# Attention of a transformer layer: a separate order of work for each engine, and other kinds for some score units

## The chip, the cores and the metric

The kernel runs on one core of a Trainium2 chip. A core has TensorE (PE, matrix products into PSUM; PEld is its loading of weights), VectorE (DVE), ScalarE (ACT, exponentials among others), GpSimd (POOL) and SyncE (SP, which issues DMA transfers and computes nothing). The engines run on their own and meet only at semaphores. The metric is the device time of one execution in microseconds; lower is better.

## What is computed

```python
def attention(x, Wq, bq, Wk, bk, Wv, bv, Wo, bo):      # B, S, D, H = 2, 2048, 512, 16; HD = 32
    q, k, v = proj(Wq, bq), proj(Wk, bk), proj(Wv, bv)  # [b, h, s, HD]
    scores = einsum('bhqd,bhkd->bhqk', q, k) / sqrt(HD) + alibi_bias
    scores = where(causal, scores, min)
    ctx = einsum('bhqk,bhkd->bhqd', softmax(scores), v)
    return ctx.reshape(b, s, d) @ Wo + bo

xn = layernorm(x)
out = x + attention(xn, ...) + moe(xn, ...)             # moe: 8 experts, top 2, F_E = 256, times SCALE
```

All is float32. The 32 pairs of batch and head are 32 passes through the same body; they are called heads here, n = 0 to 31.

## The kernel before

The program projects x to q, k and v (which go to HBM), attends head by head, and then projects the context and runs the experts. The change lies in the attention alone, in `attend`.

**Precision.** A product with single-pass operands (float32r) keeps part of the mantissa, so q, k, v and the probabilities are split into a high and a low part. `q_st` and `k_st` stack the parts along the contraction, with rows for the bias and for the maxima of the rows.

**Units.** One head has 34 score units (`S_UNITS`, NS = 34), each up to 512 query columns wide, over the causal triangle. There are 10 units with a block on the diagonal that VectorE must mask before ScalarE may read them. Each unit u passes these tokens:

- S: TensorE computes the scores into one of three banks (L1516); VectorE masks, where there is a diagonal (L1280); ScalarE takes the exponential, to `probs_hi` (L1207, not for kind W) and in full (L1208).
- L or D: the low part, probabilities minus `probs_hi`, by GpSimd (L1173, kind P) or by VectorE (L1267, kind Q, which reads the bank). A unit of kind W (whole) has no low part.
- V: TensorE multiplies the values: for P and Q with `probs_hi` and `probs_lo` (L1535, L1536), for W once in float32 (L1532, two records each).

The row maxima of the NEXT head are computed beside this: 40 tokens M (L1500 on TensorE, L1256 or L1259 on VectorE, three banks), then X, the fold over the parts (L1263), then W, a transposition on TensorE (L1505) that VectorE casts and splits into `m_rows` (L1287, L1288). SyncE writes them into the rows of the maxima in `q_st` with two small transfers (L1086, 8 KB each). O is the end of a block of 512 queries: ScalarE takes the sums out of PSUM (L1214), VectorE adds (L1294), SyncE stores (L1091, L1092).

**Order.** One string, `ORDER`, holds all tokens of a head; `attend_order()` makes the list `ATTEND` from it, and every engine walks this one list and acts on the letters that concern it. `BACK` says how many tokens at the start of a head belong to the head before (V 8, L 4, O 1). `KIND` gives the kind of each unit: 25 P, 5 W, 4 Q. The last head (n = 31) has a list of its own, `LAST_ATTEND`. What the engines do is in program order; a token waits at its semaphores, and so does all that stands behind it on the engine.

**The boundary between heads.** TensorE starts a head with two waits: for the two small writes of the maxima (`m_placed`), and for the stacks of the head after it (`st_loaded`), whose maxima it is about to compute:

```python
pe.wait_ge(m_placed, 32 * (n + 1))
if maxima:
    pe.wait_ge(st_loaded[r1], 16 * ST_DMAS * st_round)
```

**SyncE.** It walks the list too, and acts on O and W. After the store of O with u = 1 it issues the loads for head n + 2 into the slot of head n - 1 (three slots): six transfers of 256 KB and one of 16 KB for the stacks (L1079), one of 768 KB for the values (L1075), and two of 128 KB for the experts' weights (L1123). All go through one queue, q1, as the small writes do, which are issued at W, so behind these loads.

Of the kernel before, what the change touches and what calls it, by code (L numbers as in the profile page):

```python
# [29 lines left out]
ACT = mybir.ActivationFunctionType  # L30
# [3 lines left out]
P = 128  # L34
B, S, D, H = 2, 2048, 512, 16
# [8 lines left out]
CH = 512  # L44
# [36 lines left out]
NS = len(S_UNITS)  # L81
# [4 lines left out]
NM = len(M_UNITS)  # L86
# [3 lines left out]
def s_diagonals(u):  # L90

    return [at for qc, kt, q0, w, at in S_UNITS[u] if q0 == kt * P]
# [16 lines left out]
def m_diagonal(m):  # L109
# [8 lines left out]

KIND = "PPWPPPPPPWPPPPQPPPWPPQPQPPWPPWQPPP"

ORDER = ("SMMMVVVMVMMVLSSMVMLLSMVMMVOVSLMSMVSLSMLMLVSMSMVSLMLMLVMMOVSMSSVMMSVMVMDOSLMVLLSVSMVSVMSMVSMMVSMVMSLD"
         "LVSLMLLVMDLSMVSMMSSVMSVLSVXWVSLVLLDSOVSVLLS")
BACK = {'V': 8, 'L': 4, 'O': 1}
HEADS_RING = 3
P_RING = 9

# [5 lines left out]
S_BANK = [u % S_BUFS for u in range(NS - 1)] + [1]  # L136


def attend_order():

    units = {"S": list(range(NS)), "M": list(range(NM)), "V": list(range(NS)), "X": [0], "W": [0],
             "L": [u for u in range(NS) if KIND[u] == "P"], "D": [u for u in range(NS) if KIND[u] == "Q"],
             "O": list(range(S // CH))}
    order, seen = [], collections.Counter()
    for kind in ORDER:
        at = seen[kind] - BACK.get(kind, 0)
        order.append((kind, units[kind][at], int(at < 0)))
        seen[kind] += 1
    assert all(seen[kind] == len(units[kind]) for kind in units)
    return order  # L150


ATTEND = attend_order()

LAST_KIND = "".join("PW"[u in LAST_WHOLE] for u in range(NS))
LAST_LAG = 4


def last_order():

    waiting = {k: [(k, u, 1) for u in range(n)] for k, n in (("V", 0), ("L", 0), ("O", 0))}
    for kind, u, back in ATTEND:
        if back:
            waiting[kind].append((kind, u, 1))
    waiting["V"] += [("V", u, 0) for u in range(NS)]
    waiting["L"] += [("L", u, 0) for u in range(NS) if LAST_KIND[u] == "P"]
    waiting["O"] += [("O", u, 0) for u in range(S // CH)]
    due = [2] + [u + LAST_LAG + 3 for u in LAST_UNIT]
    order, late = [], BACK["V"]
    for u in range(NS + LAST_LAG + 4):  # L170
        if u < NS:
            order.append(("S", u, 0))
        while waiting["L"] and (waiting["L"][0][2] or waiting["L"][0][1] < u):
            order.append(waiting["L"].pop(0))
        if u >= NS:
            order += waiting["L"]
            waiting["L"] = []

        for _ in range(2):
            if waiting["V"] and (waiting["V"][0][2] or waiting["V"][0][1] <= u - LAST_LAG):  # L180
                order.append(waiting["V"].pop(0))
        if waiting["O"] and due[0] <= u:
            order.append(waiting["O"].pop(0))
            due.pop(0)
    assert not any(waiting.values())
    return order


LAST_ATTEND = last_order()
LOOPS = (NH - 2) // HEADS_RING  # L190
assert LOOPS * HEADS_RING == NH - 2

# [1 line left out]
def is_last(n):  # L194
    return isinstance(n, int) and n == NH - 1
# [796 lines left out]
def attend(nc, sb, ps, sem, t):  # L992
# [15 lines left out]
    with ExitStack() as ctx:  # L1008
# [64 lines left out]
        def _(sp):  # L1073
# [22 lines left out]

            def step_n(n, r, load_ahead=True, before=True, then=None):
                maxima = not is_last(n)
                for kind, u, back in ATTEND if maxima else LAST_ATTEND:
                    if kind == "O" and (before or not back):  # L1100
                        store_context(n - back, u)

                    if kind == "O" and u == 1:
                        if load_ahead:
                            if before:
                                sp.wait_ge(pv_done, PV_START + NS * n)
                            else:
# [61 lines left out]
        @block.gpsimd  # L1169
        def _(pool):  # L1170
            def low_part(n, u):
                pool.wait_ge(p_ready, NS * n + u + 1)
                nc.gpsimd.tensor_tensor(*low_operands(u), ALU.subtract).then_inc(lo_ready_pool, 1)  # L1173

            def step_n(n, before=True):
                for kind, u, back in LAST_ATTEND if is_last(n) else ATTEND:
                    if kind == "L" and (before or not back):
                        low_part(n - back, u)
                    if is_last(n) and (kind, u) == ("S", 24):
                        split_wo()  # L1180

            def split_wo():
                pool.wait_ge(wo_hi_ready, G)
                nc.gpsimd.tensor_tensor(t["wo_lo"], t["wo_raw"], t["wo_hi"].bitcast(F32), ALU.subtract).then_inc(wo_lo_ready, 1)

            step_n(0, before=False)
            with nc.gpsimd.Fori(0, LOOPS) as i:
                for k in range(1, HEADS_RING + 1):
                    step_n(HEADS_RING * i + k)
            step_n(NH - 1)  # L1190

        @block.scalar
        def _(act):
            for p in range(2):
                act.sem_inc(ctx_stored[p], 32)
            act.sem_inc(o_added, 2)
            def weights(n, u):

                if s_diagonals(u):
                    act.wait_ge(s_masked, masked_count(n, u))  # L1200
                else:
                    act.wait_ge(s_ready, NS * n + u + 1)
                act.wait_ge(pv_done, PV_START + NS * n + u - units_between(u) + 1)
                scores = s_ps[:, S_BANK[u]]
                kind = kinds(n)[u]
                if kind != "W":
                    nc.scalar.activation(probs_hi[:, P_SLOT[u]], scores, ACT.Exp, scale=SCALE)  # L1207
                nc.scalar.activation(scores if kind == "Q" else probs[:, P_SLOT[u]], scores, ACT.Exp,  # L1208
                                     scale=SCALE).then_inc(p_ready, 1)

            def take_sums(n, qc):
                act.wait_ge(pv_done, PV_START + NS * n + LAST_UNIT[qc] + 1)
# [12 lines left out]
            def step_n(n, before=True):  # L1225
                for kind, u, back in LAST_ATTEND if is_last(n) else ATTEND:
                    if kind == "S":
                        weights(n, u)
                    if kind == "O" and (before or not back):
                        take_sums(n - back, u)  # L1230
                    if is_last(n) and kind == "S" and u == 6:
                        share_weights()
                    if is_last(n) and kind == "S" and u == 31:
                        act.wait_ge(ctx_ready, 1)
                        nc.scalar.activation(hi_first, sums_first, ACT.Copy).then_inc(hi_ready, 1)
                    if is_last(n) and kind == "S" and 10 <= u < 10 + 2 * G and u % 2:
                        high_wo((u - 10) // 2)

            step_n(0, before=False)
            with nc.scalar.Fori(1, NH - 1) as n:  # L1240
                step_n(n)
            step_n(NH - 1)

        @block.vector
        def _(dve):
            step = Links(dve, dve_step)
            V = nc.vector
# [197 lines left out]
            def step_n(n, before=True):  # L1445
                maxima = not is_last(n)
                pieces = None if maxima else place_tokens()
                for kind, u, back in ATTEND if maxima else LAST_ATTEND:
                    if back and not before:
                        continue  # L1450
                    if kind == "S":
# [40 lines left out]
        def _(pe):  # L1492
# [68 lines left out]
            def step_n(n, r, v_round, st_round=None, before=True):  # L1561
# [2 lines left out]
                pe.wait_ge(m_placed, 32 * (n + 1))  # L1564
                if maxima:
                    pe.wait_ge(st_loaded[r1], 16 * ST_DMAS * st_round)
                for kind, u, back in ATTEND if maxima else LAST_ATTEND:
                    if not maxima and (kind, u) == ("S", 9):
                        count_tokens()
                    if not maxima and (kind, u) == ("S", 27):  # L1570
# [611 lines left out]
```

## Time and profile before

| | |
|---|---|
| runs | 1968.24, 1972.61, 1977.61 us; median 1972.61 |
| the profiled execution, its span | 1970.9 us |
| busy over the span | TensorE 96%, ScalarE 71%, VectorE 76%, GpSimd 70% |
| 406.0 to 1439.5 us, 29 heads | TensorE 98%, ScalarE 93%, VectorE 89%, GpSimd 88% |

Times inside the trace are microseconds from the start of the span. A matmul's duration overlaps that of the next one, so the distance between starts tells what one costs, and a busy TensorE is not one at its peak. A bracket at the end of a row of the timeline tells how long the engine was idle ahead of it, and what ended that. The time from head to head is read at an instruction that comes once per head.

### The profile page before, as it was taken

The page shows a single profiled execution, that of the slowest core. Times are in us where ns is not written, and L with a number is a line of the kernel's source. Part 1 is how long each engine was busy: PE and PEld are TensorE (multiplying, and loading weights), DVE is VectorE, ACT ScalarE, POOL GpSimd, SP SyncE. Part 2 cuts the span into 40 slices and gives each one's busy share as a digit, 9 for nine tenths or more (in the row PEclk, how much of TensorE's full clock was granted, in tenths as well). Part 3 has the DMA queues.
Part 4 walks back from the last instruction along what each step waited for, and adds up shares of the span by engine and source line. Part 5 has one row for each costly group of instructions (what it writes and reads, how often), then busy time and mean ns, then how long its engine had stood idle before and what let it go on. Part 6 is the DMA issues. An engine that isn't in the chain of part 4 may idle for free. (4 is left out here: it accounts for less than half of the span.)

```text
span 1970.9 us, 39142 instructions
## 1 busy us (share of the span) xinstructions
PE 1897.6 (96%) x8656; PEld 1425.0 (72%) x8657; DVE 1501.2 (76%) x3466; ACT 1400.8 (71%) x2728; POOL 1372.3 (70%) x1183
## 2 busy tenths in 40 slices
PE   6999999999999999999999999999998989999997
PEld 5787777676767777777677776776756767887876
DVE  6454566888989989899899898898966965666654
ACT  4333322998999989999999899998973335555554
POOL 4111113898988989889889898898948846666664
PEclk9999999999999999999999999999999999999998
DMA  8577758242242432423324224243226766656554
GB/s 268 193 260 258 272 179 283 75 114 64 73 104 61 97 80 63 113 62 81 96 62 108 69 71 106 61 96 81 62 72 183 252 197 118 104 103 104 104 99 66
DMA packets 119241, 242.13 MB, mean 123 GB/s; under 512 B 17632, under 2 KB 54368, under 8 KB 112896
## 3 DMA queue, kind: packets, MB, share of 16 engines
q1 hardware_dynamic: 101120, 205.84, 36.0%
q0 software_dynamic: 18080, 35.81, 10.3%
q8 instruction: 18, 0.29, 0.1%
q14 instruction: 23, 0.19, 0.0%
HBM read 139.28 MB, written 104.21 MB: 124 GB/s over the span
## 5 line engine op out<-in xcount | busy, mean ns | idle before, releaser
L1173 POOL TENSOR_TENSOR probs_lo<-probs,probs_hi 128x512 fp32r<-128x512 f32 x781 | 984.1, 1291 | 158.6 <-ACT probs L1208 156.7
L1207 ACT ACTIVATE probs_hi<-s_ps 128x512 fp32r<-128x512 f32 x905 | 602.0, 665 | 84.3 <-DVE s_ps L1280 80.2
L1208 ACT ACTIVATE probs<-s_ps 128x512 f32<-128x512 f32 x964 | 613.3, 670 | 9.8 <-DVE s_ps L1280 6.4
L1259 DVE TENSOR_REDUCE m_part<-m_ps 128x1 f32<-128x512 f32 x744 | 491.1, 685 | 9.5 <-PE m_ps L1500 5.9
L1516 PE MATMUL s_ps<-q_st,k_st 100*128 100x512 f32 (+3 forms) x880 | 327.9, 413 | 16.5 <-ACT probs L1208 11.8
L1500 PE MATMUL m_ps<-k_st,q_st 98*128 98x512 f32 (+2 forms) x840 | 282.0, 377 | 0.3 <-DVE m_part L1256 0.3
L1535 PE MATMUL o_ps<-probs_hi,v_split 128*96 128x512 f32 (+3 forms) x720 | 266.8, 380 | 1.7 <-POOL probs_lo L1173 1.7
L1536 PE MATMUL o_ps<-probs_lo,v_split 128*96 128x512 f32 (+3 forms) x720 | 259.2, 363 | 0.0
L1256 DVE CUSTOM_DVE_ANT_0 m_ps<-m_ps,mask_row 128x128 f32<-128x128 f32 x496 | 242.0, 498 | 22.5 <-PE m_ps L1500 16.3
L1516 PEld LDWEIGHTS s_ps<-q_st,k_st 100*128 100x128 f32 x880 | 161.5, 190 | 103.0 <-ACT probs L1208 37.9
L621 POOL TENSOR_TENSOR v_rows<-v_raw,v_rows 128x512 fp32r<-128x512 f32 x32 | 41.2, 1291 | 229.4 <-ACT v_rows L677 229.4
L1500 PEld LDWEIGHTS m_ps<-k_st,q_st 98*128 98x128 f32 x840 | 156.8, 190 | 51.1 <-issue 10.2
L1954 POOL DMA_INDIRECT out<-y,tile_rows x71 | 122.5, 1726 | 79.4 <-DMA out<-y,tile_rows 61.9
L1516 PE MATMUL s_ps<-q_last,k_last 100*128 100x512 f32 (+3 forms) x400 | 144.6, 402 | 4.7 <-ACT probs L1208 4.7
L1536 PEld LDWEIGHTS o_ps<-probs_lo,v_split 128*96 128x96 f32 x720 | 117.7, 164 | 37.2 <-issue 5.6
L1535 PEld LDWEIGHTS o_ps<-probs_hi,v_split 128*96 128x96 f32 x720 | 117.5, 163 | 28.8 <-issue 8.7
L1532 PE MATMUL o_ps<-probs,v_split 128*96 128x512 f32 (+3 forms) x320 | 136.3, 521 | 0.0
L1500 PE MATMUL m_ps<-k_last,q_last 98*128 98x512 f32 (+3 forms) x400 | 133.5, 374 | 0.0
L1535 PE MATMUL o_ps<-probs_hi,v_last 128*96 128x512 f32 (+3 forms) x340 | 125.8, 379 | 0.0
L1280 DVE TENSOR_TENSOR s_ps<-s_ps,consts 128x256 f32<-128x256 f32 (+1 forms) x320 | 116.6, 382 | 11.3 <-PE s_ps L1516 8.7
L1267 DVE TENSOR_TENSOR probs_lo<-s_ps,probs_hi 128x512 fp32r<-128x512 f32 x124 | 85.4, 689 | 50.5 <-ACT s_ps L1208 43.7
L1536 PE MATMUL o_ps<-probs_lo,v_last 128*96 128x512 f32 (+3 forms) x340 | 122.8, 364 | 0.0
(236 smaller groups left out, 3658.2 us busy)
## 6 DMA issues: line engine op xcount, KB each, us to landing
v_d<-v_rows SPq DMA_DIRECT2D x7, 3072.0 KB, 9.4
v_split<-v_d SPq DMA_DIRECT2D x22, 768.0 KB, 8.5
k_st<-k_hi_d SPq DMA_DIRECT2D x44, 256.0 KB
q_st<-q_hi_d SPq DMA_DIRECT2D x44, 256.0 KB
xn_d<-xs SPq DMA_DIRECT2D x8, 1024.0 KB, 11.7
q_hi_d<-qk_hi SPq DMA_DIRECT2D x32, 256.0 KB, 8.0
q_lo_d<-qk_lo SPq DMA_DIRECT2D x32, 256.0 KB, 7.9
k_hi_d<-qk_hi SPq DMA_DIRECT2D x32, 256.0 KB, 3.5
```

What stands on the lines that cost most here:

```text
L1173: nc.gpsimd.tensor_tensor(*low_operands(u), ALU.subtract).then_inc(lo_ready_pool, 1)
L1207: nc.scalar.activation(probs_hi[:, P_SLOT[u]], scores, ACT.Exp, scale=SCALE)
L1208: nc.scalar.activation(scores if kind == "Q" else probs[:, P_SLOT[u]], scores, ACT.Exp, scale=SCALE).then_inc(p_ready, 1)
L1256: V.tensor_tensor_reduce(scores, scores, mask_row[:, M_WIDE - w:], 1.0, NEG, ALU.add, ALU.max, top).then_inc(m_taken, 1)
L1259: V.tensor_reduce(top, scores, AX.X, ALU.max).then_inc(m_taken, 1)
L1280: V.tensor_tensor(blocks, blocks, t["consts"][:, 2:3, :].to_broadcast([P, len(at), P]), ALU.add).then_inc(s_masked, 1)
L1500: nc.tensor.matmul(m_ps[:, m % M_BUFS, 0:w], q_st[r][0:ROW_MAX, qt * P:(qt + 1) * P], k_st[r][0:ROW_MAX, k0:k0 + w], start=True, stop=True ...
L1516: last = nc.tensor.matmul(s_ps[:, S_BANK[u], at:at + w], k_st[r][0:ROWS, kt * P:(kt + 1) * P], q_st[r][0:ROWS, q0:q0 + w], start=True, sto ...
L1532: last = nc.tensor.matmul(dst, values.bitcast(F32), probs[here], start=(kt == 0), stop=True, skip_group_check=True)
L1535: nc.tensor.matmul(dst, values, probs_hi[here], start=(kt == 0), stop=True, skip_group_check=True)
L1536: last = nc.tensor.matmul(dst, values, probs_lo[here], start=False, stop=True, skip_group_check=True)
L1954: nc.gpsimd.indirect_dma_start(out=out, out_offset=bass.IndirectOffsetOnAxis(ap=rows[:, r:r + 1], axis=0), in_=y[:, p, :], in_offset=None, ...
```

## The change

`ORDER` becomes `ORDERS`, one string each for TensorE, ScalarE, VectorE and GpSimd. `attend_order(engine)` makes a list for each; an engine's string holds only its own letters. SyncE walks VectorE's list. `BACK` is per engine: V 7 on TensorE, L 4 on GpSimd, O 1 on ScalarE and O 2 on VectorE. `KIND` now has 26 P, 3 W (units 1, 3, 26 in place of 2, 9, 18, 26, 29) and 5 Q (7, 9, 13, 21, 30 in place of 14, 21, 23, 30). In the list of the last head the tokens left over from the head before are those of the new lists, at slightly other places.

```diff
-KIND = "PPWPPPPPPWPPPPQPPPWPPQPQPPWPPWQPPP"
-ORDER = ("SMMMVVVMVMMVLSSMVMLLSMVMMVOVSLMSMVSLSMLMLVSMSMVSLMLMLVMMOVSMSSVMMSVMVMDOSLMVLLSVSMVSVMSMVSMMVSMVMSLD"
...
-BACK = {'V': 8, 'L': 4, 'O': 1}
+KIND = "PWPWPPPQPQPPPQPPPPPPPQPPPPWPPPQPPP"
+ORDERS = {"PE": ("MVMVMSMVSMSVMMSMVSVMSVSMSMVSVMMMSVVSSVMMMVSMVMSVMSMVMSVMVSSMMSVMMSVVSMMSMVMSMVSVVMMSVSMSMVMSMVSMSMVS"
...
+BACK = {("PE", "V"): 7, ("ACT", "O"): 1, ("DVE", "O"): 2, ("POOL", "L"): 4}
-    for kind in ORDER:
-        at = seen[kind] - BACK.get(kind, 0)
+    for kind in ORDERS[engine]:
+        at = seen[kind] - BACK.get((engine, kind), 0)
-ATTEND = attend_order()
+ATTEND = {engine: attend_order(engine) for engine in ORDERS}
             def step_n(n, r, load_ahead=True, before=True, then=None):
-                for kind, u, back in ATTEND if maxima else LAST_ATTEND:
+                for kind, u, back in (ATTEND if maxima else LAST_ATTEND)["DVE"]:
                     if kind == "O" and (before or not back):
                         store_context(n - back, u)
```

VectorE, the last third of head 0 (the loop's body has the same order), before: L1294 is the sum of O (first that of O0, then O1), L1267 a low part by VectorE (first D14), L1280 a mask, L1256 and L1259 are maxima, whose 14 last follow O1.

```order
L1294 TENSOR_TENSOR high_sums<-o_ps,high_sums 32x512
L1259 TENSOR_REDUCE m_part<-m_ps 128x1 x2
L1256 ISA m_ps,m_part<-m_ps,mask_row 128x512
L1256 ISA m_part 128x1
L1259 TENSOR_REDUCE m_part<-m_ps 128x1 x2
L1267 TENSOR_TENSOR probs_lo<-s_ps,probs_hi 128x512
L1294 TENSOR_TENSOR high_sums<-o_ps,high_sums 32x512
L1259 TENSOR_REDUCE m_part<-m_ps 128x1
L1280 TENSOR_TENSOR s_ps<-s_ps,consts 128x128
L1256 ISA m_ps,m_part<-m_ps,mask_row 128x128
L1256 ISA m_part 128x1
```

The same engine in the changed kernel, whose lines are two higher: from the low part D21 and the sum of O1 to the fold of the maxima (L1265) and the cast (L1289).

```order
L1269 TENSOR_TENSOR probs_lo<-s_ps,probs_hi 128x512
L1296 TENSOR_TENSOR high_sums<-o_ps,high_sums 32x512
L1261 TENSOR_REDUCE m_part<-m_ps 128x1 x3
L1258 ISA m_ps,m_part<-m_ps,mask_row 128x384
L1258 ISA m_part 128x1
L1261 TENSOR_REDUCE m_part<-m_ps 128x1 x3
L1258 ISA m_ps,m_part<-m_ps,mask_row 128x512
L1258 ISA m_part 128x1
L1265 TENSOR_REDUCE m_max<-m_part 128x16
L1289 CAST m_rows<-m_ps 16x128
```

The sum of O1 moved from behind maximum 25 to behind maximum 31 (of 0 to 39), and with it SyncE's store and its ten loads: eight maxima are left between them and the fold.

TensorE at the end of a head before: the transposition W (L1505), then the products V22 to V25 and the scores S30 to S33 by turns, up to the end of the body.

```order
L1505 MATMUL m_ps<-consts,m_max 16x128
L1535 MATMUL o_ps<-probs_hi,v_split 96x512
L1536 MATMUL o_ps<-probs_lo,v_split 96x512
L1516 MATMUL s_ps<-q_st,k_st 128x512
L1535 MATMUL o_ps<-probs_hi,v_split 96x512
L1536 MATMUL o_ps<-probs_lo,v_split 96x512
L1516 MATMUL s_ps<-q_st,k_st 128x512
L1535 MATMUL o_ps<-probs_hi,v_split 96x512
L1536 MATMUL o_ps<-probs_lo,v_split 96x512
L1516 MATMUL s_ps<-q_st,k_st 128x512
```

In the changed kernel the same place holds W (L1507), V24, S32, V25, the whole unit V26 and S33, and that is the end of the body.

```order
L1507 MATMUL m_ps<-consts,m_max 16x128
L1537 MATMUL o_ps<-probs_hi,v_split 96x512
L1538 MATMUL o_ps<-probs_lo,v_split 96x512
L1518 MATMUL s_ps<-q_st,k_st 128x512
L1537 MATMUL o_ps<-probs_hi,v_split 96x512
L1538 MATMUL o_ps<-probs_lo,v_split 96x512
L1534 MATMUL o_ps<-probs,v_split 96x512
L1518 MATMUL s_ps<-q_st,k_st 128x128
L1518 MATMUL s_ps<-q_st,k_st 128x384
```

V22, V23, S30 and S31 moved from behind W to ahead of it, and V26 came behind it. The next head begins with M0 V27 M1 V28 M2 S0 in place of S0 M0 M1 M2 V26 V27 V28.

## Rows read from the trace of the kernel before

**Rows 1.** One line's instances (L1287), and the timeline of VectorE at 406.

```profile
L1287 DVE CAST m_rows<-m_ps x31: 278/279/280, 368.3 to 1439.5; 16x128 fp32r<-16x128 f32 x31
...
406.00 0.28 DVE L1287 CAST m_rows<-m_ps 16x128 fp32r<-16x128 f32 x1 [0.47 <-PE m_ps L1505]
```

**Rows 2.** Busy time by stage: stretch, length, engines, clock, DMA share, GB/s.

```profile
406.00:1439.50 1033.50, 1018.20 (x4671) 737.14 (x4670) 916.91 (x2234) 959.65 (x1944) 913.64 (x726) 1.00 0.33 82
```

**Rows 3.** Timeline at a boundary between heads: start us, us, engine, instruction, idle before.

```profile
833.75 0.28 PE L1505 MATMUL m_ps<-consts,m_max 128*16 128x128 f32 x1
...
834.16 0.28 DVE L1287 CAST m_rows<-m_ps 16x128 fp32r<-16x128 f32 x1 [0.46 <-PE m_ps L1505]
...
834.78 1.17 SPq L1086 DMA_DIRECT2D q_last<-m_rows  x2
...
837.09 0.55 PE L1516 MATMUL s_ps<-q_st,k_st 100*128 100x128 f32 x2 [0.47 <-ACT probs L1208]
...
837.48 0.41 PE L1516 MATMUL s_ps<-q_last,k_last 100*128 100x512 f32 x1
```

**Rows 4.** Timeline of TensorE inside a head, a split and a whole unit.

```profile
809.51 0.40 PE L1535 MATMUL o_ps<-probs_hi,v_split 128*96 128x512 f32 x1
...
809.98 0.40 PE L1516 MATMUL s_ps<-q_st,k_st 100*128 100x512 f32 x1
...
812.26 1.05 PE L1532 MATMUL o_ps<-probs,v_split 128*96 128x512 f32 x2
812.74 0.85 PE L1516 MATMUL s_ps<-q_st,k_st 100*128 100x128 f32 x2
813.43 0.39 PE L1500 MATMUL m_ps<-k_last,q_last 98*128 98x512 f32 x1
```

**Rows 5.** Timeline of VectorE and SyncE at O1 of the same head.

```profile
822.03 0.69 DVE L1294 TENSOR_TENSOR high_sums<-o_ps,high_sums 32x512 f32<-32x512 f32 x1
...
824.10 0.35 SPq L1079 DMA_DIRECT2D k_st<-k_hi_d  x1
...
828.61 0.35 SPq L1123 DMA_DIRECT2D gu_raw<-in_up_w  x1
```

**Rows 6.** DMA from 760 to 1000 (first row), from 824 to 837: KB, us to landing.

```profile
gu_raw<-in_up_w SPq DMA_DIRECT2D x6, 128.0 KB, 7.8
...
DMA packets 806, 2.66 MB, mean 205 GB/s; under 512 B 193, under 2 KB 481, under 8 KB 612
...
q_last<-m_rows SPq DMA_DIRECT2D x2, 8.0 KB, 2.0
```

**Rows 7.** Timeline of VectorE ahead of the mark.

```profile
830.80 1.88 DVE L1259 TENSOR_REDUCE m_part<-m_ps 128x1 f32<-128x512 f32 x3
...
832.64 0.70 DVE L1256 CUSTOM_DVE_ANT_0 m_ps<-m_ps,mask_row 128x512 f32<-128x512 f32 x1
```

**Rows 8.** The first head: SyncE and TensorE (timeline), one DMA issue.

```profile
362.37 0.35 SPq L1075 DMA_DIRECT2D v_last<-v_d  x1
...
v_last<-v_d SPq DMA_DIRECT2D x1, 768.0 KB, 10.8
...
368.95 1.16 SPq L1086 DMA_DIRECT2D q_st<-m_rows  x2
...
373.71 0.50 PE L1516 MATMUL s_ps<-q_st,k_st 100*128 100x512 f32 x1 [1.78 <-DMA q_st<-m_rows]
```

**Rows 9.** Behind attention: TensorE after two long gaps, and stretches with their clock.

```profile
1508.69 1.65 PE L1829 MATMUL out_ps<-wo_hi,ctx_hi 128*128 128x512 f32 x3 [4.87 <-ACT ctx_hi L1735]
...
1508.70:1511.00 2.30, 2.30 (x6) 1.82 (x7) 2.30 (x3) 0.89 (x1) 1.79 (x2) 0.50 0.89 311
1511.00:1513.40 2.40, 2.40 (x9) 1.90 (x8) 2.40 (x4) 0.01 (x1) 1.99 (x2) 0.66 0.60 199
...
1603.36 0.90 PE L2089 MATMUL xt_ps<-consts,xg 128*128 128x128 f32 x3 [6.01 <-DMA xg<-xn_d,tile_rows]
1603.30:1606.00 2.70, 2.23 (x9) 1.46 (x9) 0.69 (x1) 0.60 (x1) 0.71 (x1) 0.50 0.21 74
```

More of the change, by code:

```diff
@@ L116 @@
 LAST_UNIT = [max(u for u in range(NS) for part in S_UNITS[u] if part[0] == qc) for qc in range(S // CH)]
-KIND = "PPWPPPPPPWPPPPQPPPWPPQPQPPWPPWQPPP"
-ORDER = ("SMMMVVVMVMMVLSSMVMLLSMVMMVOVSLMSMVSLSMLMLVSMSMVSLMLMLVMMOVSMSSVMMSVMVMDOSLMVLLSVSMVSVMSMVSMMVSMVMSLD"
-         "LVSLMLLVMDLSMVSMMSSVMSVLSVXWVSLVLLDSOVSVLLS")
-BACK = {'V': 8, 'L': 4, 'O': 1}
+KIND = "PWPWPPPQPQPPPQPPPPPPPQPPPPWPPPQPPP"
+ORDERS = {"PE": ("MVMVMSMVSMSVMMSMVSVMSVSMSMVSVMMMSVVSSVMMMVSMVMSVMSMVMSVMVSSMMSVMMSVVSMMSMVMSMVSVVMMSVSMSMVMSMVSMSMVS"
+              "VVSWVSVVS"),
+          "ACT": ("SSSSSSOSSSSOSSSSSSOSSSSSSSSSSSSSSSSOSS"),
+          "DVE": ("MMMSMSMMSOMMMMSMSOMDMMDMMMMOMMDMMMSMSMMMSMMMMMDOMMMMMMMMXWDSS"),
+          "POOL": ("LLLLLLLLLLLLLLLLLLLLLLLLLL"),}
+BACK = {("PE", "V"): 7, ("ACT", "O"): 1, ("DVE", "O"): 2, ("POOL", "L"): 4}
 HEADS_RING = 3
@@ L136, with attend_order @@
 S_BANK = [u % S_BUFS for u in range(NS - 1)] + [1]
[L139 to L143, printed above, removed]
+def attend_order(engine):
+    units = {"S": [u for u in range(NS) if engine != "DVE" or s_diagonals(u)], "M": list(range(NM)), "V": list(range(NS)),
+             "X": [0], "W": [0], "L": [u for u in range(NS) if KIND[u] == "P"],
+             "D": [u for u in range(NS) if KIND[u] == "Q"], "O": list(range(S // CH))}
     order, seen = [], collections.Counter()
-    for kind in ORDER:
-        at = seen[kind] - BACK.get(kind, 0)
+    for kind in ORDERS[engine]:
+        at = seen[kind] - BACK.get((engine, kind), 0)
         order.append((kind, units[kind][at], int(at < 0)))
         seen[kind] += 1
-    assert all(seen[kind] == len(units[kind]) for kind in units)
+    assert all(seen[kind] == len(units[kind]) for kind in seen)
     return order
-ATTEND = attend_order()
+ATTEND = {engine: attend_order(engine) for engine in ORDERS}
 LAST_KIND = "".join("PW"[u in LAST_WHOLE] for u in range(NS))
@@ L159, in last_order @@
 def last_order():
[L161 to L164, printed above, removed]
+    waiting = {k: sorted({(k, u, 1) for order in ATTEND.values() for kind, u, back in order if kind == k and back})
+               for k in "VLDO"}
+    due = [*range(3 - len(waiting["O"]), 3)] + [u + LAST_LAG + 3 for u in LAST_UNIT]
     waiting["V"] += [("V", u, 0) for u in range(NS)]
@@ L167, in last_order @@
     waiting["O"] += [("O", u, 0) for u in range(S // CH)]
-    due = [2] + [u + LAST_LAG + 3 for u in LAST_UNIT]
-    order, late = [], BACK["V"]
+    order = waiting["D"]
     for u in range(NS + LAST_LAG + 4):
@@ L184, in last_order @@
             due.pop(0)
-    assert not any(waiting.values())
+    assert not any(waiting[kind] for kind in "VLO")
     return order
-LAST_ATTEND = last_order()
+LAST_ORDER = last_order()
+LAST_ATTEND = {engine: [token for token in LAST_ORDER if not token[2] or token in ATTEND[engine]] for engine in ORDERS}
 LOOPS = (NH - 2) // HEADS_RING
@@ L1175, in step_n @@
             def step_n(n, before=True):
-                for kind, u, back in LAST_ATTEND if is_last(n) else ATTEND:
+                for kind, u, back in (LAST_ATTEND if is_last(n) else ATTEND)["POOL"]:
                     if kind == "L" and (before or not back):
@@ L1225, in step_n @@
             def step_n(n, before=True):
-                for kind, u, back in LAST_ATTEND if is_last(n) else ATTEND:
+                for kind, u, back in (LAST_ATTEND if is_last(n) else ATTEND)["ACT"]:
                     if kind == "S":
@@ L1447, in step_n @@
                 pieces = None if maxima else place_tokens()
-                for kind, u, back in ATTEND if maxima else LAST_ATTEND:
+                for kind, u, back in (ATTEND if maxima else LAST_ATTEND)["DVE"]:
                     if back and not before:
@@ L1566, in step_n @@
                     pe.wait_ge(st_loaded[r1], 16 * ST_DMAS * st_round)
-                for kind, u, back in ATTEND if maxima else LAST_ATTEND:
+                for kind, u, back in (ATTEND if maxima else LAST_ATTEND)["PE"]:
                     if not maxima and (kind, u) == ("S", 9):
```

## The prediction, written before the changed kernel was run

> **What bounds the kernel now.** I read first how long one head lasts. The cast of the row maxima (L1287) runs once per head; I call its start the mark of a head. From the mark at 406.00 to the last one at 1439.5 there are 29 heads [rows 1], 35.64 us each. The first head, from 368.3 to 406.00, took 37.7. Over that stretch TensorE is 98% busy, ScalarE 93%, VectorE 89% and GpSimd 88% [rows 2]; TensorE's figure contains overlap, so next I read one boundary between heads row by row.
>
> The reader is to see a ring there [rows 3]. TensorE transposes the maxima at 833.75 (token W), the mark follows 0.41 us later at 834.16, SyncE issues the two small writes of the maxima into q_st at 834.78, and the first matmul of the next head starts at 837.48, 3.32 us after the mark. TensorE's loop body begins with a wait for these writes (`m_placed`) and for the next head's loads (`st_loaded`), so nothing of the new head can start before. From 837.48 to the next mark 32.15 us pass (the interval less 3.32), nearly all of them TensorE work. A head is therefore 3.3 us from mark to restart, plus TensorE's work from restart to the next W, plus 0.41. ScalarE has a little slack; it hides inside this ring.
>
> **The change, part by part.**
>
> *Kinds of units.* Two units fewer are whole. A whole unit takes TensorE 0.88 us: from its first record at 812.26 to 813.43 there are 1.17 us, of which the score pair behind it (128 and 384 columns, 512 in all) has 0.29. A split unit of the same width takes 0.47, from 809.51 to 809.98 [rows 4]. TensorE saves 2 x 0.41 = 0.82 us per head. ScalarE gets two more exponentials of 0.49 us (959.65 us busy over 1944 instructions [rows 2]), so its work rises from 33.1 to 34.1 us a head, GpSimd one more low part, VectorE one more. None of these passes the length of head that follows below, so they cost nothing in it.
>
> *TensorE's order.* Behind W stood V22 S30 V23 S31 V24 S32 V25 S33; now V24 S32 V25 V26 S33 (the order in the section on the change shows it). The old tail is W 0.09 + four products 1.88 + three scores 0.69 + the pair 0.29 = 2.95 us, the new one 0.09 + 0.94 + 0.88 + 0.23 + 0.29 = 2.43 us. So 0.52 us of work moves from behind the mark, where it covered the latency of the small writes, to ahead of it. Work from restart to mark: 32.15 + 0.52 - 0.82 = 31.85 us.
>
> *The moved loads.* This is the term that decides. SyncE walks VectorE's order, and at token O1 it stores a part of the context and then issues the loads of the head after next: six of 256 KB, a bias row, 768 KB of values, two of 128 KB of expert weights. O1 waits for VectorE's sum. Before, that sum ran at 822.03, the first load was issued at 824.10, 10.06 us ahead of the mark, and the last at 828.61 [rows 5]; such a last one takes 7.8 us to land (median of six heads), to 836.4, 2.25 us after the mark, and the small writes issued behind it landed 2.0 us after their issue, just behind [rows 6]. The loads thus end right before they would hurt anybody. Now O1 stands behind maximum 31 and D21 on VectorE; between it and the fold are eight maxima in place of fourteen. Latest case: VectorE goes through these eight without a pause. Three reductions took 1.88 us less the overlap, 0.60 each; six of them 3.6, the diagonal one of 384 columns 0.6, and from the last one to the mark 1.52 (832.64 to 834.16) [rows 7]. Sum 5.7 us. The old distance from the end of the O1 sum (822.72) to the mark is 11.4, so the shift is at most 5.7 us. Earliest case: VectorE keeps up with TensorE. There nine products of 0.47, nine scores and eight maxima of 0.23 (half the 0.47 of a split unit) and maximum 31 itself stand ahead of W, 8.2 us. The reduction ends some 0.8 us into that, D21 and the sum take 0.69 each, and 0.41 lie between W and mark: the O1 sum ends 6.4 us ahead of the mark, a shift of 5.0. I take 5.4, nearer to the late case, since D21 waits for ScalarE, which is fuller now. Then the first load is issued 4.65 us ahead of the mark and the last one lands at 2.25 + 5.4 = 7.65 us after it.
>
> Do the small writes come behind them? The first head answers: its queue held one more load of 768 KB. The values issued at 362.37 landed after 10.8 us, at 373.2; the small writes were issued from 368.95 on, and TensorE, which waited for them by the trace, started at 373.71, 5.38 us after the mark instead of 3.3 [rows 8]. The head was 37.7 us long instead of 35.6: the delay went into the head one for one. From the landing of the last load to the restart there are 373.71 - 373.2 = 0.5 us, 0.6 with the rounding of both: 7.65 + 0.6 = 8.25 us after the mark, against 3.3. The loads of k and q themselves, which TensorE also awaits, land about 2.3 us before the last one, earlier than the small writes.
>
> Length of a head: 8.25 + 31.85 = 40.1 us, 4.5 more than 35.64.
>
> *The clock.* TensorE's work behind W ends with S33, which waits for ScalarE's unit 31; at 837.09 it did so already [rows 3], 2.9 us after the mark. From there to 8.25 TensorE idles about 5 us in every head. The nearest rows are two gaps outside attention: after 4.87 us of idle the granted clock was 0.50 (1.2 GHz) from 1508.7 to 1511.0 and 0.66 on average in the 2.4 us behind that, so about 3.9 us of work ran at half clock; after 6.01 us of idle it was again 0.50 in the 2.7 us that followed [rows 9]. At half clock 3.9 us of work lose 1.95 us. TensorE is what the ring waits for at that place, so the loss is whole. The shorter gaps inside attention lowered nothing: the clock was 1.00 over the whole stretch [rows 2]. I take 1.95; bounds 0 and 2.4.
> The Trainium skill, page TensorE: Matmul & The Clock Gate, section Part 1: The HAM clock gate, says that TensorE falls back to 1.2 GHz after idling and recovers by working; by that rule every head pays, and the two rows agree.
>
> *Sum.* Per head 4.5 + 1.95 = 6.45 us. It applies to the 30 intervals between the 31 marks: 194 us. Behind the last mark and in the last head the order hardly changes, and I cost it at nothing. The profiled span is 1970.9 us, the median of the runs 1972.6; 1972.6 + 194 = 2166 us.
>
> **The rivals.**
>
> *Loads late, clock stays full.* Everything as above, but the idle stretch does not lower the clock, or lowers it only within the idle. 30 x 4.5 = 135 us: 2108 us. For it: the gap may shrink to 4 us when S33 is late. Against it: both rows with gaps of that size.
>
> *Small writes pass the loads.* If the writes were interleaved with the loads, the restart would wait for the last load of k and q alone, at about 5.4 + 0.2 = 5.6 us. A head of 5.6 + 31.85 = 37.4: +1.8, 30 x 1.8 = 54 us, 2027 us. The first head speaks against it.
>
> *The loads stream faster and end in time; the change is faster.* One mechanism, at the same boundary: the 2.66 MB of the window moved at a mean of 205 GB/s over its 13 us, gaps included [rows 6]. If the ten loads, now issued next to a mark where the other queues are quiet, were through within 7 us of the first issue, the last would land by 2.4 us after the mark and the restart would stay at 3.3. Then a head is 3.3 + 31.85 = 35.15 us, and if the new order also removes the half microsecond that TensorE waits elsewhere (ScalarE's stalls behind the masks), 34.65: 30 x 1.0 = 30 us less, 1943 us. The point from which it decides is that 7 us; every microsecond beyond costs 30 us. Against it: both measured trains of loads took 12 us or more from first issue to last landing.
> The Trainium skill, page DMA: Bandwidth & Descriptors, section Specifications, gives a fabric ceiling of 435 GB/s; at that rate 2.66 MB would take 6.1 us and this rival would hold, with 1943 us. The window's own mean, 205 GB/s, does not agree, and I go by the row.
>
> *More stalls.* With separate orders and only three score banks, ScalarE may wait for the masks or TensorE for the low parts 1 us more per head: +30 us, 2196 us. That the kinds or orders don't take effect is excluded: the listing shows the moved instructions.
>
> **How the numbers follow.** Late loads with the clock loss 0.62 (2166, and 2196 with more stalls among it), late loads at full clock 0.20 (2108), writes that pass 0.08 (2027), faster streaming 0.10, of which 0.07 reaches more than 0.5% below (1943) and 0.03 is lost in stalls and ends within 0.5%. Half a percent, 10 us, is about what a measurement of this kernel can tell from no change. The range reaches from late loads at full clock with the smaller shift (2108 - 12, rounded down) to the clock loss at its bound of 2.4 us with 1 us of stalls (2166 + 14 + 30 + 9 for the largest shift): 2090 to 2220. Faster 0.07, same 0.03, slower 0.90.
>
> **What would show it.** Marks 42 us apart, 40 if the clock stays; the first k_st load issued 4 to 5 us ahead of the mark; a wait of TensorE for q_st<-m_rows of about 5 us in each head; the small writes landing about 7 us after their issue instead of 2; a granted clock clearly below 1.00 in the stretch of attention; whole products down to three per head; ScalarE idle behind the boundary, not at the masks. I am wrong if the marks are 35 us apart or less (loads through in time), if the wait names k or q loads and is 2 us, or if the O1 sum stands much more than 6.5 us ahead of the mark.

## The result and the profile after

The changed kernel takes 2173.1 us (median; 2168.1 to 2173.6), against 1970.9 us for the kernel before measured beside it. The ratio is 1.10, 95% interval 1.099 to 1.104: 10% slower. The forecast was 2166 us, range 2090 to 2220.

The page of the changed kernel: every engine is busy for a smaller share of a longer span.

```profile
span 2171.6 us, 39427 instructions
PE 1933.8 (89%) x8656; PEld 1490.0 (69%) x8657; DVE 1516.5 (70%) x3497; ACT 1422.2 (65%) x2790; POOL 1407.2 (65%) x1214
PEclk9999998899899989988998999899899999999999
```

The marks (first and last of 31) and a stretch from 405 us to the last of them, columns as in [rows 1, 2]:

```profile
L1289 DVE CAST m_rows<-m_ps x31: 278/279/282, 367.1 to 1645.9; 16x128 fp32r<-16x128 f32 x31
...
405.00:1645.90 1240.90, 1064.16 (x4700) 805.25 (x4699) 937.89 (x2273) 985.19 (x2015) 953.36 (x759) 0.91 0.28 70
```

Thirty intervals of (1645.9 - 367.1) / 30 = 42.63 us, against (1439.5 - 368.3) / 30 = 35.71 before: +6.9 us per head, 208 us in all. Ahead of the first and behind the last mark the program became 7 us shorter (span 2171.6 less 1645.9 plus 367.1, against 1970.9 less 1439.5 plus 368.3). The mean granted clock in the stretch fell from 1.00 [rows 2] to 0.91.

One boundary in the timeline, the counterpart of [rows 3, 5]. The reader is to see four distances: the sum of O1 (745.32) to the mark (752.12), the first load (747.39) to the mark, the mark to the restart (760.63), and how long a pair of products takes behind the restart.

```profile
745.32 0.69 DVE L1296 TENSOR_TENSOR high_sums<-o_ps,high_sums 32x512 f32<-32x512 f32 x1
...
747.39 0.35 SPq L1081 DMA_DIRECT2D k_last<-k_hi_d  x1
...
751.90 0.35 SPq L1125 DMA_DIRECT2D gu_raw<-in_up_w  x1
...
752.12 0.28 DVE L1289 CAST m_rows<-m_ps 16x128 fp32r<-16x128 f32 x1 [0.85 <-PE m_ps L1507]
...
752.74 1.16 SPq L1088 DMA_DIRECT2D q_st<-m_rows  x2
...
753.91 0.55 PE L1518 MATMUL s_ps<-q_st,k_st 100*128 100x128 f32 x2
...
760.63 0.45 PE L1502 MATMUL m_ps<-k_last,q_last 98*128 98x128 f32 x1 [6.16 <-DMA q_st<-m_rows]
760.87 0.68 PE L1537 MATMUL o_ps<-probs_hi,v_split 128*96 128x512 f32 x1
761.35 0.63 PE L1538 MATMUL o_ps<-probs_lo,v_split 128*96 128x512 f32 x1
761.78 0.41 PE L1502 MATMUL m_ps<-k_last,q_last 98*128 98x256 f32 x1
```

The first load is issued 4.73 us ahead of the mark (10.06 before). The restart comes 8.51 us behind it (3.32 before), after 6.16 us of idle that ended with the small writes. The pair of products from 760.87 to 761.78 takes 0.91 us, twice the 0.47 of [rows 4].

From 749 to 758 us the core's transfer engines are busy all the time (the columns are those of [rows 2]: the share of the transfer engines is 1.00, at 250 GB/s):

```profile
749.00:758.00 9.00, 5.47 (x23) 3.33 (x21) 4.12 (x10) 7.20 (x15) 9.00 (x8) 0.91 1.00 250
```

The waits of the changed kernel (total us, times, longest), and the landing of the small writes:

```profile
PE m_ps L1502 <- DMA q_st<-m_rows: 125.3, 21, 8.0
PEld m_ps L1502 <- DMA q_st<-m_rows: 63.2, 10, 6.7
PE m_ps L1502 <- DMA q_last<-m_rows: 60.9, 10, 6.6
...
ACT probs_hi L1209 <- DVE s_ps L1282: 250.1, 31, 10.2
...
DMA to landing us min/median/max: 1.8/6.9/8.9
```

TensorE waits 186 us for the small writes in 31 boundaries (its weight loads wait beside it). ScalarE's 250 us in 31 waits for the first mask are the same stretch seen one engine later, not a second loss.

### The profile page after: what moved, and what is told of

Read it like the earlier page. It is cut to its first block and busy times, and to the rows that moved or that the text cites. A ratio compares the mean times of both kernels' runs of the same rounds, so it can differ in the third digit from the quotient of the medians.

```text
span 2171.6 us, 39427 instructions
## 1 busy us (share of the span) xinstructions
PE 1933.8 (89%) x8656; PEld 1490.0 (69%) x8657; DVE 1516.5 (70%) x3497; ACT 1422.2 (65%) x2790; POOL 1407.2 (65%) x1214
## 5 line engine op out<-in xcount | busy, mean ns | idle before, releaser
L1175 POOL TENSOR_TENSOR probs_lo<-probs,probs_hi 128x512 fp32r<-128x512 f32 x812 | 1020.3, 1290 | 327.7 <-ACT probs L1210 324.9
L1209 ACT ACTIVATE probs_hi<-s_ps 128x512 fp32r<-128x512 f32 x967 | 646.2, 668 | 252.6 <-DVE s_ps L1282 250.1
L1502 PE MATMUL m_ps<-k_st,q_st 98*128 98x512 f32 (+2 forms) x840 | 307.1, 400 | 123.3 <-DMA q_st<-m_rows 62.1
L1502 PEld LDWEIGHTS m_ps<-k_st,q_st 98*128 98x128 f32 x840 | 168.5, 204 | 181.4 <-issue 63.3
L1537 PE MATMUL o_ps<-probs_hi,v_split 128*96 128x512 f32 (+3 forms) x741 | 286.8, 395 | 1.7 <-POOL probs_lo L1175 1.7
L1538 PE MATMUL o_ps<-probs_lo,v_split 128*96 128x512 f32 (+3 forms) x741 | 285.9, 387 | 0.0
L1502 PE MATMUL m_ps<-k_last,q_last 98*128 98x512 f32 (+3 forms) x400 | 145.6, 398 | 63.2 <-DMA q_st<-m_rows 63.2
L1502 PEld LDWEIGHTS m_ps<-k_last,q_last 98*128 98x128 f32 x400 | 80.0, 204 | 90.2 <-issue 65.4
L1538 PE MATMUL o_ps<-probs_lo,v_last 128*96 128x512 f32 (+3 forms) x350 | 135.5, 388 | 0.0
L2100 PE MATMUL h_ps<-gu_hi,ex_hi 128*128 x284 | 119.0, 419 | 0.1
```

The costliest lines, as they stand in the source:

```text
L1502: nc.tensor.matmul(m_ps[:, m % M_BUFS, 0:w], q_st[r][0:ROW_MAX, qt * P:(qt + 1) * P], k_st[r][0:ROW_MAX, k0:k0 + w], start=True, stop=True ...
L1537: nc.tensor.matmul(dst, values, probs_hi[here], start=(kt == 0), stop=True, skip_group_check=True)
L1538: last = nc.tensor.matmul(dst, values, probs_lo[here], start=False, stop=True, skip_group_check=True)
L2100: last = nc.tensor.matmul(h_ps[:, p], lhs[:, p, k], rhs, start=(k == 0 and m == 0), stop=(k == KD - 1 and m == 2))
```

## The experiments

The theory: SyncE's ten loads, moved behind a later O1, delay the two small writes of the maxima, for which TensorE waits at the start of each head; the idle stretch lowers its clock in addition. The rivals: the new orders or kinds stall the engines by themselves; the clock costs nothing; it is the loads of k and q that are awaited; it is the one queue and its order.

**Take the moved loads back, keep the rest of the change.** In SyncE's step all ten loads go behind O0; the second branch keeps only the special work of the two last heads:

```diff
-                    if kind == "O" and u == 1:
+                    if kind == "O" and u == 0:
                         if load_ahead:
...
+                        if before:
+                            load_gate_up(n)
+                    if kind == "O" and u == 1:
                         if then:
                             then()
-                        if before:
-                            load_gate_up(n)
```

> The changed kernel with one thing undone: SyncE issues the ten loads behind O0 instead of O1, some 15 us ahead of the mark. The separate orders and the new kinds stay. If the late loads are the whole loss: the last load lands ahead of the mark, the small writes land 3.1 us behind it, the restart is at 3.4 us, a head is 3.4 + 31.85 = about 35.2 us, and the time is 2173 - 30 x 7.4 = about 1950 us, at or a little below the kernel before. If the new orders themselves stall the engines (rival), the boundary is healed but the marks stay 38 us apart or more, over 2040 us. The granted clock in attention returns to 1.00.

Measured: 1958.7 us, ratio to the kernel before 0.993 (0.991 to 0.995). The marks and the small writes:

```profile
L1290 DVE CAST m_rows<-m_ps x31: 278/279/279, 369.2 to 1430.3; 16x128 fp32r<-16x128 f32 x31
...
404.60:1430.00 1025.40, 999.34 (x4670) 754.53 (x4669) 922.86 (x2262) 973.01 (x2002) 949.62 (x755) 1.00 0.32 82
...
DMA to landing us min/median/max: 1.8/1.8/1.9
```

35.37 us per head at a clock of 1.00. The whole loss is gone, with the orders and kinds of the change in place: they are not its cause. What is left of the change is a small gain.

**The late loads alone, in the kernel before.** SyncE waits for maximum 34 (below, the larger dose), or for maximum 28 (the smaller one, with 29 in place of 35):

```diff
                         if load_ahead:
+                            sp.wait_ge(m_taken, M_SLOTS * (n + 1) + 35)
                             if before:
```

> The kernel before with one part of the change alone: SyncE waits for maximum 34 to be reduced before it issues the loads, so that the first one is issued about 4.6 us ahead of the mark, as in the changed kernel; orders and kinds are those of before. If late loads are the cause: last load about 7.7 us behind the mark, restart 8.3 to 8.6, and the clock falls: a head of 8.4 + 32.15 + up to 2 = 41 to 42.5 us, the time 1971 + 30 x 5 to 7 = 2120 to 2180 us. If the loss is from the orders (rival), the time stays within 20 us of 1971.

> As the run before it, with a smaller dose: the loads wait for maximum 28, about 2 us later than in the kernel before (first one some 8 us ahead of the mark). Late loads with a queue in order: last load about 4.3 us behind the mark, restart 4.9 in place of 3.3, +1.6 us per head and no loss of clock, since the idle stretch stays near 2 us: 1971 + 48 = about 2020 us. If the loss came mainly from the clock, or if the small writes could pass the loads, this dose would cost under 15 us.

Measured: 2217.2 us (ratio 1.124, 1.121 to 1.127) and 2019.9 us (1.025, 1.022 to 1.029). Marks, stretch and landing, first of the larger dose, then of the smaller one:

```profile
L1288 DVE CAST m_rows<-m_ps x31: 278/279/281, 367.9 to 1684.9; 16x128 fp32r<-16x128 f32 x31
...
404.00:1684.90 1280.90, 1106.20 (x4711) 784.24 (x4710) 931.52 (x2251) 971.47 (x1962) 920.21 (x732) 0.90 0.27 68
...
DMA to landing us min/median/max: 1.8/7.4/8.9
```

```profile
L1288 DVE CAST m_rows<-m_ps x31: 278/279/280, 367.2 to 1482.6; 16x128 fp32r<-16x128 f32 x31
...
404.00:1482.60 1078.60, 1036.87 (x4677) 744.41 (x4676) 923.91 (x2237) 960.98 (x1947) 914.02 (x727) 0.99 0.32 79
...
DMA to landing us min/median/max: 1.8/3.0/4.4
```

The larger dose makes a head of the old kernel 43.90 us long, +8.2, which is more than the 5 to 7 expected. Averaged over the 30 heads the restart is 9.1 us behind the mark, later than the 8.3 to 8.6 expected, and the work from there to the next mark takes 34.8 us in place of 32.2: 2.6 us are lost to a clock of 0.90, where up to 2 were allowed. The first load is issued 4.2 us ahead of the mark, half a microsecond nearer than in the changed kernel, so the dose is somewhat larger than that of the change. The late loads alone are thus enough for the whole loss; how much of it the new orders and kinds make up for can't be read from this run.

The smaller dose costs 1.5 us per head (37.18), close to the 1.6 expected, but it is put together in another way. The restart moved by 1.0 us (4.5 in place of 3.5 on average) and not by 1.6. The other 0.5 us is the clock, which was expected to stay full: in 8 of the 30 heads it fell, though TensorE had idled only 1.3 to 1.8 us at the boundary. Two heads of this run, from restart to next mark, one with the fall and one without (columns as in [rows 2], the clock is the third number from the end):

```profile
596.20:630.05 33.85, 33.85 (x150) 24.32 (x151) 29.32 (x71) 29.45 (x61) 28.08 (x23) 0.95 0.27 59
634.50:666.75 32.25, 32.20 (x150) 23.53 (x151) 29.47 (x72) 29.79 (x61) 28.07 (x23) 1.00 0.28 62
```

That the time met the forecast is luck; the split did not.

**The loads early in the kernel before**, edited as in the first experiment:

> The kernel before with its loads issued behind O0, as in e1_early_loads: orders and kinds of before. It tells how much of the gain of that run over the kernel before belongs to the place of the loads. In the kernel before the last load lands 2.2 us behind the mark and the small writes at 3.1, as in e1_early_loads (3.05), so the loads did not hold them up except in the first head. Expected: 2 us from the first head and at most 0.1 us from each other one, 1966 to 1971 us, and the gain of e1_early_loads is then from the orders and the kinds. Rival: the gain is from the loads, and this one is near 1959 us too.

Measured: 1968.0 us, ratio 0.998 (0.996 to 0.999), 4 to 6 us less than the kernel before; the marks stand 35.62 us apart, and the first head no longer has its extra 2 us. Of the 13 us that the first experiment gains over the kernel before, 9 are thus from the orders and kinds.

**Keep TensorE busy while it waits.** The changed kernel with products that nobody uses:

```diff
+                if before and maxima:
+                    for _ in range(20):
+                        nc.tensor.matmul(m_ps[:, 2, :], q_st[(r - 1) % HEADS_RING][0:ROW_MAX, 0:P],
+                                         k_st[(r - 1) % HEADS_RING][0:ROW_MAX, 0:M_WIDE], start=True, stop=True)
                 pe.wait_ge(m_placed, 32 * (n + 1))
```

> The changed kernel with 20 products of 512 columns added ahead of the wait for the small writes in every head, into the bank of the maxima that is free there; their result is used by nobody. They take some 4.6 us of an idle stretch of 6.2, so they cover no time themselves. If the fall of the clock costs 1.95 us per head as in the sum: the clock in attention returns to 1.00, marks 40.6 us apart instead of 42.6, 2173 - 60 = about 2113 us. If TensorE is not what the ring waits for behind the restart, or the fall costs nothing (rival), the time stays at 2173; if the added work delays the restart, it is above.

Measured: 2127.9 us (ratio 1.079, 1.075 to 1.082). The loads are as late as in the changed kernel:

```profile
L1289 DVE CAST m_rows<-m_ps x31: 278/279/282, 369.6 to 1600.0; 16x128 fp32r<-16x128 f32 x31
...
414.00:1600.00 1186.00, 1142.47 (x5251) 868.98 (x5250) 924.97 (x2263) 974.30 (x2003) 949.83 (x755) 0.99 0.29 72
...
DMA to landing us min/median/max: 1.8/6.9/9.4
```

More work, 45 us less time. A head is 41.0 us in place of 42.6. The restart is where it was, 8.5 us behind the mark on average in both kernels; what shrank is the work from restart to next mark, from 34.1 to 32.5 us, so the 1.6 us are the clock. The expected 2 us were not reached whole, since the clock still fell in 8 of the 30 heads (33.5 us of work there). The other 22 heads need 32.1 us, just as with early loads: there the whole 2.0 us came back. The rival that the clock costs nothing is out.

**Only the stacks late.** The changed kernel with the values and the experts' weights loaded behind O0:

```diff
+                    if kind == "O" and u == 0:
...
+                            load_values(n + 2, (r + 2) % HEADS_RING)
+                        if before:
+                            load_gate_up(n)
                     if kind == "O" and u == 1:
                         if load_ahead:
-                            load(n + 2, (r + 2) % HEADS_RING)
+                            for dst, src in slot_loads(t, n + 2, (r + 2) % HEADS_RING):
+                                sp.dma_start(dst, src).then_inc(st_loaded[(r + 2) % HEADS_RING], 16)
```

> The changed kernel with the values and the experts' weights (1 MB of the 2.6) loaded behind O0, and only the stacks of k and q and the bias row (1.6 MB) left behind O1. If the volume that stands in the queue sets the delay: the last of k and q lands at about 5.1 us behind the mark as before, the small writes 0.3 later, the restart is at 5.6 in place of 8.4, the idle stretch of TensorE 3.3 us in place of 6.3; a head 37.6 us, up to 1 more for the clock: 2173 - 30 x 4.0 to 5.0 = 2025 to 2053 us. If the restart depends on the k and q loads themselves and not on the rest (rival), the time stays at 2173.

Measured: 2086.9 us (ratio 1.058, 1.054 to 1.061). The writes land 4.2 us after their issue, not 6.9, and TensorE still waits for them and not for the stacks:

```profile
L1293 DVE CAST m_rows<-m_ps x31: 277/279/282, 368.6 to 1557.9; 16x128 fp32r<-16x128 f32 x31
...
404.00:1557.90 1153.90, 1054.37 (x4690) 797.95 (x4689) 934.44 (x2270) 982.05 (x2011) 950.75 (x758) 0.94 0.30 74
...
PE m_ps L1506 <- DMA q_st<-m_rows: 68.4, 21, 3.7
```

With 1 MB less in flight the writes come 2.7 us sooner, as expected. The time is 34 us above the expected range: an idle stretch of 2.7 to 3.9 us, in place of 6, still brought the clock down in 26 of the 30 heads (0.94 on average). That cost 1.75 us a head, and I had allowed 1. A head is 39.6 us, 3.0 less than in the changed kernel.

**The small writes through another queue.** GpSimd issues them behind its last low part, and SyncE no longer does, in the changed kernel (first run) and with early loads (second run):

```diff
                     if kind == "L" and (before or not back):
                         low_part(n - back, u)
+                    if kind == "L" and u == 28 and not back and not is_last(n):
+                        pool.wait_ge(m_rows_ready, n + 2)
+                        pool.sem_inc(rows_held, 1)
+                        for dst, src in maxima_places(t, r1):
+                            nc.gpsimd.dma_start(dst, src).then_inc(m_placed_pool, 16)
```

> The changed kernel with its late loads, but with the two small writes of each head (from the second mark on the first included) issued by GpSimd through its own queue behind its last low part of the head, in place of SyncE's. It asks whether the small writes are late because they stand in the same queue as the loads, or because all queues share the transfer engines. If it is the order in one queue: the writes land some 3 to 5 us behind the mark, the restart then waits for the last load of k and q at 5.1 to 5.3 us, 3.1 us less than now, the idle stretch of TensorE shrinks to 3 us and a head to 38 to 39.5 us: 2173 - 30 x 3.5 to 4.5 = 2040 to 2070 us. If the engines are simply full (rival), the writes land at 7 us or later and the time stays above 2140. GpSimd's own low parts may come up to 1 us later.

> e6_other_queue with its loads moved behind O0: GpSimd issues the small writes 1.5 and 2.0 us behind the mark, and nothing else is in flight. It tells what GpSimd's own path costs without traffic. If the 5.9 us to landing in e6_other_queue came from the loads: here they land 2 to 3 us after their issue, 4.0 to 4.5 us behind the mark, a head is 36.3 to 36.8 us, the time 1990 to 2005 us. If GpSimd's path itself takes 6 us (rival), they land at 7.5 to 8 and the time is above 2080 us.

Measured: 2173.7 us, the same as the changed kernel (ratio to the kernel before 1.103, 1.100 to 1.106), and 2000.1 us (two executions; ratio 1.014, 1.012 to 1.016). The DMA issues of the first run (issuer, count, KB, median us to landing), then the landing times of the second:

```profile
q_st<-m_rows POOLq DMA_DIRECT2D x42, 8.0 KB, 5.9
```

```profile
DMA to landing us min/median/max: 1.6/1.7/1.9
```

By itself GpSimd's path takes 1.7 us; beside the loads of another queue it takes 5.9. So the delay is not a matter of standing behind the loads in one queue: with either queue the second write landed within 0.4 us of the last load, 8.1 us behind the mark here and 8.3 in the changed kernel (medians of the heads). How the transfer engines come to hold the small writes back so long is not shown. Changing the queue does not help; clearing the transfer engines does. By itself the other queue costs time: 2000.1 us against 1958.7 for early loads with SyncE's writes. GpSimd issues the writes 0.9 us later, which moves the restart by 0.7 us, and with the longer idle stretch (1.4 to 1.7 us) the clock falls in 11 of 30 heads, 0.5 us a head on average.

**One unit more whole**, on top of the first experiment (unit 9, its low part taken out of VectorE's order):

```diff
-KIND = "PWPWPPPQPQPPPQPPPPPPPQPPPPWPPPQPPP"
+KIND = "PWPWPPPQPWPPPQPPPPPPPQPPPPWPPPQPPP"
```

> e1_early_loads with unit 9 whole (one W more, one Q fewer, its low part taken out of VectorE's order). It tells what a whole unit is worth to the ring: TensorE 0.41 us more, ScalarE 0.49 and VectorE 0.6 us less per head. If TensorE's work bounds the ring: 35.37 + 0.41 us a head, 1959 + 12 = 1971 us. If ScalarE bounds it (rival), the head gets shorter and the time is below 1955 us.

Measured: 1965.3 us (ratio 0.997, 0.996 to 0.998), 6.6 us above the 1958.7 of the first experiment; a head is 35.56 us. The direction is that of a ring bound by TensorE, at half of the 0.41 us per head. If the other units behave like unit 9, the two fewer whole units of the change are worth some 0.4 us a head, not 0.82. Why one unit is worth only 0.2 was not looked into.

**Shorten the boundary.** Two steps on top of the first experiment. The first small write is issued right behind the cast, which VectorE reports by a semaphore of its own, `m_cast`; then also, on TensorE, W stands one product and one score earlier:

```diff
-                sp.wait_ge(m_rows_ready, n + 1)
-                for dst, src in maxima_places(t, r):
-                    sp.dma_start(dst, src).then_inc(m_placed, 16)
+                high, low = maxima_places(t, r)
+                sp.wait_ge(m_cast, n)
+                sp.dma_start(*high).then_inc(m_placed, 16)
+                sp.wait_ge(m_rows_ready, n + 1)
+                sp.dma_start(*low).then_inc(m_placed, 16)
...
-              "VVSWVSVVS"),
+              "VWVSVSVVS"),
```

> e1_early_loads with one step of the boundary shortened: SyncE issues the first small write right behind the cast, and only the second one waits for the subtraction too. In e1_early_loads the writes are issued 0.6 and 1.2 us behind the mark and land at 3.05. If this latency bounds the ring (TensorE idles 1.2 us a head there), both writes come 0.3 us sooner, a head is 35.1 us in place of 35.37, and the time 1959 - 30 x 0.28 = about 1950 us. If ScalarE or VectorE bounds the head by now (rival), it stays at 1959.

> e7_first_write_sooner and in addition W one product and one score earlier on TensorE (S30 V22 W V23 S31 in place of S30 V22 V23 S31 W), so that 0.7 us more of its work lies behind the mark. VectorE's fold ends 0.45 us ahead of W in e1_early_loads, so W can start at most 0.35 to 0.45 us sooner and TensorE waits some 0.3 us for it. By the ring: another 0.35 us per head, 34.75 us a head, about 1940 us. Rival: ScalarE, with 33 us of work, and VectorE stall elsewhere and give less than 5 us.

Measured: 1949.8 us (ratio 0.988, 0.986 to 0.991) and 1938.4 us (0.982, 0.980 to 0.985). The marks of the second, and its boundary:

```profile
L1293 DVE CAST m_rows<-m_ps x31: 278/279/280, 370.6 to 1411.2; 16x128 fp32r<-16x128 f32 x31
...
1410.78 0.28 PE L1512 MATMUL m_ps<-consts,m_max 128*16 128x128 f32 x1
1411.19 0.28 DVE L1293 CAST m_rows<-m_ps 16x128 fp32r<-16x128 f32 x1 [0.46 <-PE m_ps L1512]
...
1411.50 0.52 SPq L1089 DMA_DIRECT2D q_st<-m_rows  x1
1412.06 0.59 SPq L1091 DMA_DIRECT2D q_st<-m_rows  x1
```

34.69 us per head. Each step gave what the ring says, 0.3 and 0.4 us per head. This version keeps the separate orders and the new kinds and is 1.8% faster than the kernel before, 10.8% faster than the changed one.

## Why the prediction was right, point by point

- **The ring** was read rightly. A head is the time from mark to restart plus TensorE's work up to the next mark. The table has both parts, worked out from the starts in the traces as means over the 30 heads between the marks (us); the restart is the first product or score of the new head.

| kernel | mark to restart | restart to next mark | a head | heads with the clock below 1.00 |
|---|---|---|---|---|
| before | 3.5 | 32.2 | 35.7 | 0 |
| changed | 8.5 | 34.1 | 42.6 | 30 |
| changed, loads early | 3.2 | 32.1 | 35.4 | 0 |
| before, loads late, larger dose | 9.1 | 34.8 | 43.9 | 30 |
| before, loads late, smaller dose | 4.5 | 32.7 | 37.2 | 8 |
| changed, TensorE kept busy | 8.5 | 32.5 | 41.0 | 8 |
| changed, only the stacks late | 5.75 | 33.9 | 39.6 | 26 |

- **The shift of the loads.** Forecast 5.4 us, bounds 5.0 and 5.7. Measured: the sum of O1 ends at 746.01, 6.1 us ahead of the mark, in place of 11.4: a shift of 5.3. The first load stands 4.73 us ahead, forecast 4.65. (The sum for the earliest case comes to 8.4 us with its own terms and not 8.2, so that bound was 4.8.)
- **The restart.** Forecast 8.25 us, measured 8.51 at the boundary shown and 8.5 on average. The argument from the first head held: one more load in flight had delayed the writes and the head one for one.
- **The mechanism in the queue** was half wrong. I took the small writes to stand behind the loads in their queue. The run with another queue shows that they are as late from a queue of their own. The forecast number did not depend on it, but the remedy does. The rival in which the writes pass the loads did not occur in either queue.
- **The work from restart to mark.** Forecast 31.85 us; at full clock, with early loads, it is 32.14. The term that is off by 0.3 is most likely the saving of the whole units, 0.82 in the sum and about half of that by the run with unit 9 whole.
- **The clock.** Forecast 1.95 us per head. In the changed kernel the work takes 34.14 us on average, with early loads and a clock of 1.00 it takes 32.14: 2.0 us. The mean agrees, and in part that is luck: the single heads lose between 1.3 and 2.75 us, and two rows from outside attention could not tell that. The idle stretch was forecast at 5 us and was 6.16. S33 started at 753.91, 1.8 us behind the mark in place of 2.9, since the new tail is shorter and S33 no longer waits for ScalarE (its row has no bracket); that changed nothing in the price. The forecast also took it that short gaps cost nothing, as they did before; the runs with the smaller dose and with GpSimd's queue show that an idle stretch of 1.3 to 1.8 us brings the clock down in some heads.
- **The rest of the program** I costed at nothing; it became 7 us shorter, as the spans show. No cause is shown, and the part behind the last mark lies between 525 and 532 us in all the profiled executions, without a pattern by kernel (the larger dose in the kernel before has 532, the kernel before 531, the changed one 526). Per head 6.45 us were forecast and 6.93 measured, +14 us over 30 heads; the 7 us less elsewhere take half of that back, which leaves 2166 against 2173. The 4.5 us of the sum, too, are the difference of a boundary read in a head of 35.47 us (834.16 to 869.63) and the mean head of 35.64; with the same head on both sides it is 4.6.
- **The faster rival**, loads that stream through in 7 us, fell: from the first issue to the last landing it is 12.8 us (median of the heads), against 12.3 before. The new orders were never slow by themselves, so its other half, a head near 35 us, is just what the first experiment shows.

## What to carry to other kernels

When an engine gets an order of its own, look at what other engines walk that order: here SyncE followed VectorE's list, and a token that means a sum on one engine means 2.6 MB of loads on another. A small transfer on which a loop's next pass waits must be issued into quiet transfer engines; look up when the large ones before it have landed, and keep them a known distance ahead. Of a wait at the head of a loop, first count how much work is left to cover it, then the latency itself: here each 0.3 to 0.4 us taken from the boundary came back in full in every head.

## What the runs showed of the hardware that I had not expected

- Two writes of 8 KB from a queue of their own took 5.9 us beside 2.6 MB of loads from another queue, against 1.7 us alone. They landed 8.1 us behind the mark; from the loads' own queue it was 8.3.
- The transfer engines were busy all the time (share 1.00) while they moved 250 GB/s.
- Twenty products without use, 4.6 us of work per head, made the kernel 45 us faster, because they kept TensorE's granted clock at 0.99 in place of 0.91.
- The clock fell by heads and not in proportion. With 0.8 to 1.0 us of idle at the boundary it stayed at 1.00 in all 30 heads (loads early); with 0.5 to 2.6 us (1.5 on average, smaller dose) it fell in 8 heads, which cost each of them 1.6 us and the others nothing; with 2.7 to 3.9 us it fell in 26, with 5.5 to 8.0 us in all 30 (the changed kernel).
